# Attention and feed-forward layer: the output weights loaded later, and the feed-forward tiles at an even spacing

### What does this kernel compute?

```python
def rope(x, sin, cos):            # halves of the 64 columns of a head
    lo, hi = x[..., :32], x[..., 32:]
    return concat([lo * cos + hi * sin, hi * cos - lo * sin])

xn = layernorm(x)                                 # x: (8, 1024, 256)
q, k, v = split(xn @ W_in.T + b_in)               # 16 heads of 64 each
att = softmax(causal(rope(q) @ rope(k).T / 8))
attn = concat(att @ v) @ W_out.T + b_out
prev = shift_rows_down_by_one(xn)
xr, xk = mu_r * xn + (1 - mu_r) * prev, mu_k * xn + (1 - mu_k) * prev
ffn = sigmoid(xr @ W_r.T) * (square(relu(xk @ W_k.T)) @ W_v.T)
out = x + attn + ffn
```

### What does the change do?

Three things move, and none is added or removed. The load of `wo` and of the output bias goes from the first loads to behind the far layout of unit 0. The loads of unit 2's weights go from ahead of the near layout to behind it. The feed-forward tiles start at steps 4, 8, 12 and 16 of units 6 and 7 counted through, and not at 0, 6, 12 and 16; `xsum` goes with them, the first from the last step of unit 5 to the fourth step of unit 6, and unit 6 takes fewer row maxima in its fifth step.

```diff
     if nxt < NP:
-        counts = (0, 0, 0, 0, 4, 1, 3, 3, 2, 3, 2, 2) if u == 1 else (0, 0, 0, 0, 4, 3, 2, 2, 2, 3, 2, 2)
+        counts = (0, 0, 0, 0, 4, 1, 3, 3, 2, 3, 2, 2) if u == 1 else (0, 0, 0, 0, 2, 2, 3, 3, 3, 3, 2, 2) if u == NP - 2 else (0, 0, 0, 0, 4, 3, 2, 2, 2, 3, 2, 2)
...
     if u == NP - 3:
-        at[11, "a"] += ffn(0, "xsum")
         at[11, "c"] += [("ffw", {})]
     if u == NP - 2:
-        for f, s in ((1, 4), (2, 8), (3, 11)):
-            at[s, "a"] += ffn(f, "xsum")
-    for f, first in enumerate((0, 6, 12, 16)):
+        for f, s in ((0, 3), (1, 6), (2, 9), (3, 11)):
+            at[s, "c"] += ffn(f, "xsum")
+    for f, first in enumerate((4, 8, 12, 16)):
...
-    ev += hi(0, 0) + values(0, 0) + [("wload", dict(u=2)), ("wvload", dict(u=2)), ("near_operands", {})] + values(1, 0) + lo(0, 0)
-    ev += [("near_rest", {})]
+    ev += hi(0, 0) + values(0, 0) + [("near_operands", {})] + values(1, 0) + lo(0, 0)
+    ev += [("near_rest", {}), ("wload", dict(u=2)), ("wvload", dict(u=2))]
...
-    ev += [("warm", dict(k=4))] + maxima(0, 0, 8) + lo(1, 0) + project(1, 0, 1) + [("mt", dict(far=0, u=0))] + [("far_rest", {}), ("far_operands", {})]
+    ev += [("warm", dict(k=4))] + maxima(0, 0, 8) + lo(1, 0) + project(1, 0, 1) + [("mt", dict(far=0, u=0))] + [("far_rest", {}), ("far_operands", {}), ("out_load", {})]
...
-                for dst, src in ((wo_sb[:, :, :], wo.rearrange("(n p) d -> p n d", p=P)),
-                                 (bo_sb, bo.rearrange("(o d) -> o d", o=1).broadcast_to([P, D]))):
-                    dma(dst, src).then_inc(weights_in, 16)
...
+            def do_out_load(e):
+                dma(wo_sb[:, :, :], wo.rearrange("(n p) d -> p n d", p=P)).then_inc(weights_in, 16)
+                dma(bo_sb, bo.rearrange("(o d) -> o d", o=1).broadcast_to([P, D])).then_inc(weights_in, 16)
```

More of the change, by code:

```diff
@@ L1292, in _ @@
             run(sp, dict(xload=do_xload, first_loads=do_first_loads, near_operands=do_near_operands, near_rest=do_near_rest,
-                         far_operands=do_far_operands, operands=do_operands, operands_rest=do_operands_rest, wload=do_wload, wvload=do_wvload, mt=do_mt, ffw=do_ffw,
+                         far_operands=do_far_operands, out_load=do_out_load, operands=do_operands, operands_rest=do_operands_rest, wload=do_wload, wvload=do_wvload, mt=do_mt, ffw=do_ffw,
                          store=do_store, last_store=do_last_store))
```

### What did one profiled run look like?

The page is one execution under the profiler, slowest core; times in us unless marked ns, Lnnn a source line. Parts: engine busy times, 40 slices in busy tenths (PEclk is TensorE's granted clock), DMA queues, the critical chain, the costliest instruction groups (busy, mean ns, idle before and its releaser), DMA issues. The chain is left out here.

```text
span 361.1 us, 6084 instructions; the slowest of 8 cores (358.7 to 361.1 us)
## 1 busy us (share of the span) xinstructions
PE 342.9 (95%) x1723; PEld 234.0 (65%) x1723; DVE 243.6 (67%) x541; ACT 169.1 (47%) x333; POOL 265.7 (74%) x353
## 2 busy tenths in 40 slices
PE   7878999999999999999999999999997999999995
PEld 3655768746765676657675768576754665676654
DVE  4856583578667657884698569847867469664743
ACT  5640632554446245633555264616364374636441
POOL 3446788879877977795779867985799758693670
PEclk9996999999999999999999999999999999999999
DMA  7883489004930691039501950096027800000003
GB/s 180 279 172 113 117 174 206 4 0 103 220 88 0 138 213 33 0 71 218 119 4 28 227 126 0 1 220 131 2 87 168 185 0 2 1 0 2 0 29 90
DMA packets 18689, 33.91 MB, mean 94 GB/s; under 512 B 4064, under 2 KB 11232, under 8 KB 18656
## 3 DMA queue, kind: packets, MB, share of 16 engines
q1 hardware_dynamic: 17664, 32.29, 38.8%
q10 hardware_dynamic: 992, 1.23, 1.5%
HBM read 7.22 MB, written 1.05 MB: 23 GB/s over the span
## 5 line engine op out<-in xcount | busy, mean ns | idle before, releaser
L1173 POOL TENSOR_TENSOR acc_sb<-acc_sb,p_sb 128x512 f32<-128x512 f32 (+3 forms) x154 | 154.6, 1035 | 22.8 <-PE y_ps L665 22.8
L879 ACT ACTIVATE p_sb<-st_ps 128x512 f32<-128x512 f32 (+3 forms) x160 | 73.3, 467 | 82.1 <-PE st_ps L652 70.1
L651 PE MATMUL st_ps<-q,k 128*128 128x512 f32 (+1 forms) x192 | 74.7, 390 | 0.9 <-ACT p_sb L879 0.5
L1046 DVE CUSTOM_DVE_ANT_0 masked<-g_ps,mask_b 128x256 bf16<-128x256 f32 (+3 forms) x128 | 61.1, 499 | 15.1 <-PE g_ps L630 14.7
L630 PE MATMUL g_ps<-k,q 128*128 128x384 f32 (+3 forms) x192 | 64.2, 382 | 5.5 <-DMA k<-parts 3.5
L652 PE MATMUL st_ps<-q,k 65*128 65x512 f32 (+1 forms) x192 | 66.8, 349 | 0.0
L665 PE MATMUL y_ps<-p_sb,v 128*64 128x512 f32 (+3 forms) x320 | 58.0, 470 | 1.3 <-POOL p_sb L1160 1.3
L1050 DVE TENSOR_REDUCE far_low<-g_ps 128x1 f32<-128x384 f32 (+1 forms) x64 | 41.7, 651 | 23.9 <-PE g_ps L630 23.8
L630 PEld LDWEIGHTS g_ps<-k,q 128*128 128x128 f32 (+1 forms) x192 | 36.2, 194 | 29.3 <-issue 15.6
L665 PEld LDWEIGHTS y_ps<-p_sb,v 128*64 128x64 f32 x320 | 22.3, 136 | 36.7 <-issue 28.2
L651 PEld LDWEIGHTS st_ps<-q,k 128*128 128x128 f32 x192 | 36.1, 188 | 13.5 <-ACT p_sb L879 3.4
(11 more groups left out here) (115 smaller groups left out, 519.2 us busy)
## 6 DMA issues: line engine op xcount, KB each, us to landing
k<-parts SPq DMA_DIRECT2D x84, 128.0 KB, 3.9
q<-parts SPq DMA_DIRECT2D x28, 256.0 KB, 4.1
q<-parts SPq DMA_DIRECT2D x32, 128.0 KB, 3.8
w_raw<-wqk SPq DMA_DIRECT2D x7, 256.0 KB, 4.3
out_acc<-x SPq DMA_DIRECT2D x4, 256.0 KB, 4.3
wv_raw<-wv SPq DMA_DIRECT2D x4, 256.0 KB, 6.0
wo_sb<-wo SPq DMA_DIRECT2D x1, 1024.0 KB, 7.1
k<-parts SPq DMA_DIRECT2D x16, 64.0 KB, 2.8
```

The lines of the kernel that those rows point to most:

```text
L651: mm(st, k1[s][:, h, P * j:P * j + P], q_sb[s][:, 0, h, q], start=True, stop=False)
L879: A(probs(e.n), st_ps[e.n % 2][:, c0:HALF], ACT.Exp, scale=SCALE).then_inc(S["exp_done"], 1)
L1046: ins = nc.vector.tensor_tensor_reduce(out=masked[:, e.before("max_done") % 2, 0:width], in0=g[:, 0:width], in1=mask_b[:, HALF - width:HAL ...
L1173: tt(a, a, probs(e.n), ALU.add).then_inc(S["acc_done"], 1)
```

### How long did it take before?

| | |
|---|---|
| time, median of 3 runs | 363.15 us (362.58 to 364.17) |
| the profiled execution | 362.91 us, span of the slowest core 361.1 us |
| busy, TensorE | 342.9 us (95%) |
| busy, GpSimd | 265.7 us (74%) |
| busy, VectorE | 243.6 us (67%) |
| busy, ScalarE | 169.1 us (47%) |
| load of the output weights `wo` | 1024 KB, issued at 9.85 us, 7.1 us to landing |
| DMA engines busy, 10 to 14, 18 to 22 and 22 to 26 us | 1.01, 0.86 and 0.91 |
| GpSimd in unit 6, 276 to 284 us | busy 8.00 of 8.00 us |

### What was expected?

TensorE was taken to bound the kernel, busy 342.9 of 361.1 us. Start -4.3 us, unit 6 -2.2 us and +1.0 us given back sum to -5.5 us: 357.7 us forecast, range 355.7 to 361.0 us.

### Faster or slower?

Run time went up by 2.0%.

| | before | with the change |
|---|---|---|
| time, median of 5 runs | 363.14 us | 371.26 us (370.73 to 371.76) |
| ratio of the times | 1 | 1.0203, 95% interval 1.0166 to 1.024 |
| the profiled execution | 362.91 us | 370.8 us |
| spans of the eight cores | 358.7 to 361.1 us | 362.5 to 369.1 us |

The page of the kernel after, of its slowest core (core 5): the first lines, and those of the clock and the DMA engines.

A forecast was written before the change was run, and what follows sets the result against it.

The forecast's parts named there:

- The first xsum and the first squaring move out from in front of the row sums: -2.2 us.: Unit 6: row sums wait 1.93 us for GpSimd's additions, value product 0.79 us for its mask; 2.2 of 2.72 us gained.
- Nothing else in the middle of the kernel waits so long.: Middle of the kernel: no wait as long as the 1.93 and 0.79 us in unit 6; no cost counted there.
- The clock: Start: stays up, 1 us counted of a 4 us half-speed stretch; in the slower case it falls at 50 to 62 us.
- The wait for the near layout falls by about 3.3 us; start -4.3 us.: Start: TensorE's 3.47 us wait for q and k falls about 3.3 us, plus 1 us from the clock: -4.3 us.
- The output weights are issued near 39 us into engines that are half idle.: After the start: output weights, needed at 55.9 us, load later; unit 1's operands following them are part of +1.0 us.
- strongest way to a slower time: Output weights delay unit 1's operands at 50 to 62 us, clock falls, tail stalls on ScalarE: 365.5 us; slower, chance 0.03.
- Three tiles at four-step spacing crowd unit 7: part of +1.0 us.: Unit 7: crowded feed-forward tiles, counted together with the delayed DMAs of unit 1's operands as +1.0 us given back.

### Why was the prediction wrong?

It forecast 357.7 us, and the change takes 371.26. Main cause: **the change takes two feed-forward products, and two waits, out of the fourth and fifth steps of unit 6, and TensorE then reaches the row maxima of unit 7's second head before their q and k are laid out.** The last DMA of that layout and the first maximum that reads it, on the slowest core before and on the slowest with the change (start, duration, engine and line; in brackets the wait before it):

```profile
282.34 0.58 SPq L538 DMA_DIRECT2D k<-parts  x1
288.87 0.47 PE L630 MATMUL g_ps<-k,q 128*128 128x256 f32 x1
```

```profile
285.26 0.57 SPq L537 DMA_DIRECT2D k<-parts  x1
288.90 0.55 PE L629 MATMUL g_ps<-k,q 128*128 128x256 f32 x1 [1.30 <-DMA k<-parts]
```

Before, TensorE comes to it 6.0 us after the issue (4.9 to 6.8 us over the cores); with the change it is there at 287.60 us, 1.8 us after it (1.4 to 2.5), and the layout takes 2.2 to 4.1 us to land in both. On these two cores that DMA is issued 5.5 and 6.2 us after the last scores ahead of the row sums, but from those scores to this maximum TensorE took 11.5 us before and takes 7.9 with the change. Two products of 1.6 us each have left this stretch, and so have the waits of 1.93 and 0.79 us that the change was to remove: the gain was itself part of what covered the layout. TensorE now waits 1.1 to 1.8 us, then again 1.2 to 2.0 us for VectorE at the first product, and on six of eight cores its clock falls towards the lower level in between (0.56 and 0.59 from 288 to 296 us on the slowest). The middle of unit 6, between the far row sums of unit 5 and the near ones of unit 6, so loses 5.6 us on the mean core, a product of 1.6 us that has left it counted. With the feed-forward tiles alone moved the kernel was 1.29% slower than before; with those maxima also taken later, and nothing else, it was 0.13% slower (interval -0.29% to 0.55%). In the whole change the same edit brought the loss from 2.03% to 0.43% (interval 0.12% to 0.75%). So the layout wait and what follows it make about 4 of the 7.0 us that the mean core loses; the start makes 1.25 us, and 1.4 us of the tail stay.

Point by point:

- **"The first xsum and the first squaring move out from in front of the row sums: -2.2 us."** Right: from the near to the far row sums of unit 5 it takes 14.45 us and not 16.46, a gain of 2.0 us on every core. The gain was lost again in the very next stretch.
- **"Nothing else in the middle of the kernel waits so long."** This step failed, and it decided the sign. It was read from the list of waits of the kernel before, which can't show a wait that some other work covers. The two products of the first tile and the waits for GpSimd kept TensorE from the layout's first reader until the layout had landed, and the prediction took them away without asking what stood behind them: it put this cost at nothing, and the middle of unit 6 loses 5.6 us. With the first tile left in place, so that products and waits are both back, no core waited for that layout. How much of the cover each of them gave isn't separated. But with the second tile moved two steps, a loss of 3.5 us appeared there (waits of 2.0 to 2.3 us for VectorE's mixing on all cores, clock 0.80 behind one of them), and the kernel was 1.27% slower.
- **The clock.** The prediction feared it at 50 to 62 us. In unit 6 it fell to 0.56 and 0.59 behind two waits of 0.91 and 1.30 us. Cores 4 and 7 had the same waits and kept 1.00: the middle of unit 6 took them 23.8 and 23.4 us, the others 24.7 to 26.0, and it takes 20.4 with the maxima later, or about 21.0 with the two maxima that this moves out of it. So 2.4 to 2.8 us are the waits and what hangs on them, and the clock adds 0.9 to 2.6 where it falls. The Trainium skill, in "TensorE: Matmul & The Clock Gate", section "HAM oscillation — how this bites in real kernels", describes this form: work between two DMA waits is too short, the clock is throttled in the wait, and what follows starts cold. The windows of six cores here agree, at 0.50 to 0.67 from 288 to 292 us behind the waits and 1.00 with the layout wait taken away; those of cores 4 and 7 don't, with 1.00 behind the same waits.
- **"The wait for the near layout falls by about 3.3 us; start -4.3 us."** Mis-sized by far. The 3.47 us were those of the slowest core; of the others two waited 0.21 and 0.73 us for k, and the rest not at all. With the change no core waits there, and on the mean core the first maxima come 1.1 us earlier, at 26.34 us and not 27.42. The wait isn't the same in each execution either: with the same start, in the kernel whose first tile stayed, four cores waited 2.6 to 5.5 us. Nor were the output weights what held them: with their load alone moved, the first maxima stand at 27.38 us. By that, the gain came from unit 2's weights behind the near layout. The clock, for which 1 us was counted, still fell on two cores (0.87 to 0.88 and then 0.69 to 0.70 from 26 to 34 us; before, on three, down to 0.50).
- **"The output weights are issued near 39 us into engines that are half idle."** Issued at 39.0 to 40.2 us, right, but more is given back than was gained. Before, the DMA engines of the slowest core were 0.27 busy from 44 to 48 us, and with the change they are 1.01. Behind the weights the k of unit 1's layout takes up to 7.4 us to land (3.1 to 7.4 over the cores as medians, 2.8 to 4.0 before). Two cores then wait 1.4 and 2.5 us for the row of maxima near 58 us, with the clock down to 0.60 from 60 to 64 us on the slowest, and five others wait 0.6 to 1.8 us for the far layout near 40 us, which now follows unit 2's weights. From the first scores to unit 0's near row sums the mean core takes 38.4 us and not 36.2; with the output weights alone moved it took 39.1. At those row sums the mean core is 1.25 us behind the kernel before. The prediction put this, together with the crowding of unit 7, at +1.0 us, which was too small. Its strongest way to a slower time, the weights holding up unit 1's operands, is what happened at the start, but it explains little of the 8 us: with the loads alone moved the ratio was 1.0022 (0.9987 to 1.0056). The Trainium skill, in "DMA: Bandwidth & Descriptors", section "Issuing engines are not separate DMA queues", says that transfers started by different engines run on the same 16 DMA engines and interleave. The trace agrees: the row is issued by ScalarE, the layout and the weights by SP, and the row is late with them.
- **"Three tiles at four-step spacing crowd unit 7: part of +1.0 us."** About right in size: the stretch between the far row sums of unit 6 and the near ones of unit 7 takes 25.3 us against 22.57 and has one product more, so 1.1 us are lost. A wait of 0.88 us for GpSimd's mask stands there. That it is the whole of it wasn't isolated.

What stays open: how much of the cover was products and how much was waits, how much of the 2.4 to 2.8 us each of the waits behind the first one carries, and where the 1.4 us of the tail lie that stay when the maxima are later.

### What carries over to other kernels?

Work that is moved away uncovers what it covered: before moving it, find for each transfer that lands near it when the reader will come without it, and compare that with issue plus landing time. A list of waits shows the waits of the present order alone. A wait can be cover too: when it goes, all that stands behind it comes earlier. A wait read on the slowest core is to be looked up on all cores before it enters a sum, and a large load is not free where the engines look half idle, if the next layout is issued right behind it.

### What was unexpected in the hardware?

The same waits brought the clock down on some cores and not on others in one execution: the granted clock from 288 to 292 us was 0.50 to 0.67 on six cores and 1.00 on cores 4 and 7.

VectorE's mixing of the feed-forward input, two operations on 128x255 elements in SBUF, took 2.58 us at one place and 0.87 us at another, 3.7 us later, on the same core:

```profile
295.72 2.58 DVE L1062 SCALAR_TENSOR_TENSOR wv_raw<-rope,omu_sb,wv_raw 128x255 f32<-128x255 f32 x2
...
299.43 0.87 DVE L1062 SCALAR_TENSOR_TENSOR w_raw<-rope,omu_sb,w_raw 128x255 f32<-128x255 f32 x2
```

GpSimd's timeline shows what ran beside them:

```profile
292.86 5.16 POOL L1172 TENSOR_TENSOR acc_sb<-acc_sb,p_sb 128x512 f32<-128x512 f32 x4 [7.63 <-PE y_ps L664]
297.98 1.45 POOL L1184 TENSOR_TENSOR rope<-x_hi,x_lo 128x512 f32<-128x512 f32 x1
301.67 1.04 POOL L1188 TENSOR_TENSOR v<-v 128x512 f32<-128x512 f32 x1 [2.24 <-ACT v L906]
```

The slow pair ran beside GpSimd's additions and the fast one when GpSimd had ended at 299.43 us. The product at 298.96 us was released by VectorE's addition to the output, which ran right behind the slow pair, from 298.23 us. On this core sixteen of these operations are on record: five had GpSimd idle for all or most of their time and took 0.47 us each, and the eleven beside a busy GpSimd took 0.50 to 1.50 us. That GpSimd is the reason is inferred from the times, and wasn't tried.
